# A graph layer on one core: batches of edges six tiles apart, ranks over 128 rows, stacked mean parts, and a changed seam between two stages

## The edit

Five things are changed together. A batch now holds tiles s, s+6 and s+12 of the chunk instead of three neighbours, so that flags, ranks and splits are indexed by (tile of the batch, bucket, batch) and the rank's matmuls read whole runs; the last matmul of a rank takes 128 rows of `first_b` (the rows past 44 are zero) instead of 44. The number of loaded row blocks stays 129 pairs. The last columns of x alternate between two buffers in SBUF and PSUM, with the next column's transposes ahead of the column's products. The first loads of sorted rows, and the one-hot work on them, no longer wait for the last of x's columns and for the clearing of the tables. In the steps the means are split before they are transposed, for two steps at once; high and low lie side by side, so one transpose gives 128 rows and each product with the weights takes both; the weights' high part lies twice, one over the other, and the low part over zeros. That leaves 8 matmuls of 12 in a step.

```diff
-            sp.wait_ge(s_pre, COLS + 1)
             sp.wait_ge(s_zero_super, 2 * 16)
...
             super_turn(0)
-            sp.dma_start(w1e_raw, w1[DIM:DIM + FEAT, :]).then_inc(s_w2, 16)
+            sp.wait_ge(s_pre, COLS + 1)
+            for half in range(2):
+                sp.dma_start(w1e_raw[half * FEAT:(half + 1) * FEAT, :], w1[DIM:DIM + FEAT, :]).then_inc(s_w2, 16)
...
-            save_pre(COLS - X_LAST - 1)
-            for d in range(COLS - X_LAST, COLS):
-                save_xt(d)
-                save_pre(d)
+            for n in range(X_LAST):
+                d = COLS - X_LAST + n
+                save_xt(d, (n + 1) % 2, others=1)
+                save_pre(d - 1, n % 2)
+            save_pre(COLS - 1, X_LAST % 2)
...
             def rank(c):
-                rows = rank_p.rearrange("p (n t) -> p n t", t=BT)
-                hots = in_bucket[:, bass.ds(c * BIN, BIN)].rearrange("p (n t) -> p n t", t=BT)
-                nc.tensor.matmul(rank_p, tri[:, :], in_bucket[:, bass.ds(c * BIN, BIN)], start=True, stop=False)
-                for earlier in range(1, BT):
-                    nc.tensor.matmul(rows[:, :, earlier:BT], ones[:, :], hots[:, :, 0:BT - earlier],
+                hots = in_bucket[:, bass.ds(c * BIN, BIN)]
+                nc.tensor.matmul(rank_p, tri[:, :], hots, start=True, stop=False)
+                for t in range(1, BT):
+                    nc.tensor.matmul(rank_p[:, t * TILE_BIN:BIN], ones[:, :], hots[:, 0:(BT - t) * TILE_BIN],
                                      start=False, stop=False)
-                begin = first_b[0:CHUNKS, :, 0:BUCKETS].rearrange("c s b -> c b s").unsqueeze(3).to_broadcast(
-                    [CHUNKS, BUCKETS, CB, BT])
-                nc.tensor.matmul(rank_p.rearrange("p (b s t) -> p b s t", s=CB, t=BT),
-                                 group_size[0:CHUNKS, bass.ds(c, 1)].to_broadcast([CHUNKS, P]), begin,
+                begin = first_b[:, :, :].rearrange("c b s -> c (b s)").unsqueeze(1).to_broadcast([P, BT, TILE_BIN])
+                nc.tensor.matmul(rank_p.rearrange("p (t n) -> p t n", t=BT),
+                                 group_size[:, bass.ds(c, 1)].to_broadcast([P, P]), begin,
                                  start=False, stop=True).then_inc(s_rank_p, 1)
...
-            chunk(CHUNKS - 1, TURNS, 1, ranks=False)
-            for d in range(CHUNKS, CHUNKS + X_LAST):
-                pe.wait_ge(s_x[d % TURN], d // TURN * 32 + 32)
-                transpose_x(d + X_FIRST, x_stage[d % TURN][0:NP, :])
-                first_layer_x(d + X_FIRST)
+            chunk(CHUNKS - 1, TURNS, 1, ranks=False, alone=False)
+            pe.wait_ge(s_pay, BATCHES - 2 + PSUM_FREE)
+            pe.sem_inc(s_added, SUP_FREE)
+            for n in range(X_LAST):
+                d = COLS - X_LAST + n
+                a = (d - X_FIRST) % TURN
+                pe.wait_ge(s_x[a], (d - X_FIRST) // TURN * 32 + 32)
+                transpose_x(d, x_stage[a][0:NP, :], (n + 1) % 2)
+                first_layer_x(d - 1, n % 2, others=min(n, 1))
+            first_layer_x(COLS - 1, X_LAST % 2, others=1)
...
-            pe.sem_inc(s_added, SUP_FREE)
             pe.wait_ge(s_where_in, 16)
...
             def transpose_means(g, b):
-                pe.wait_ge(s_aggt_lo, g + 1)
+                if g >= 2:
+                    pe.wait_ge(s_aggt, g - 1)
+                pe.wait_ge(s_mean_lo, g // 2 + 1)
                 for c in range(2):
-                    at = (g * 2 + c) * FEAT
-                    last = nc.tensor.transpose(aggt_p[b][:, c * NP:(c + 1) * NP], means[0:NP, at:at + FEAT],
-                                               ident[0:NP, 0:NP])
+                    both = mean_parts[g // 2 % 2][0:NP, g % 2 * 2 + c, :, :].rearrange("p s f -> p (s f)")
+                    last = nc.tensor.transpose(aggt_p[b][:, c * NP:(c + 1) * NP], both.bitcast(F32), ident[0:NP, 0:NP])
...
             def first_layer_edges(g, b):
...
-                    for w_part, part in ((0, 0), (1, 0), (0, 1)):
-                        last = nc.tensor.matmul(h_p[b][:, at:at + NW], w1er[w_part][:, k * P:(k + 1) * P],
-                                                aggt[b][part][:, :], start=(w_part == part == 0), stop=(part == 1))
+                    nc.tensor.matmul(h_p[b][:, at:at + NW], w1er[0][:, k * P:(k + 1) * P], aggt[b][:, :],
+                                     start=True, stop=False)
+                    last = nc.tensor.matmul(h_p[b][:, at:at + NW], w1er[1][:, k * P:(k + 1) * P], aggt[b][:, :],
+                                            start=False, stop=True)
...
-                    nc.vector.tensor_scalar(hots[:, h:h + HALF_C, b, :],
-                                            bucket.rearrange("p (c t) -> p c t", t=CT)[:, h:h + HALF_C, :], float(b), None,
-                                            ALU.is_equal).then_inc(s_bucket, 1)
+                    nc.vector.tensor_scalar(hots[:, h * BT:(h + HALF_C) * BT, b, :],
+                                            bucket.rearrange("p (n s) -> p n s", s=CB)[:, h * BT:(h + HALF_C) * BT, :],
+                                            float(b), None, ALU.is_equal).then_inc(s_bucket, 1)
...
+            def plane(a, part, h):
+                return attr_buf[a][:, part, :, 0:FEAT].rearrange("p (t s) f -> p t s f", s=CB)[
+                    :, :, h * HALF_S:(h + 1) * HALF_S, :]
...
-            def low_means(g, b):
-                dve.wait_ge(s_aggt, g + 1)
-                nc.vector.tensor_tensor(aggt[b][1][:, :], aggt_p[b], aggt[b][0][:, :].bitcast(F32),
-                                        ALU.subtract).then_inc(s_aggt_lo, 1)
+            def split_means(q):
+                b, n = q % 2, min(4, COLS - q * 4)
+                if q >= 2:
+                    dve.wait_ge(s_aggt_p, 2 * q - 2 + PAIR)
+                whole = means[0:NP, q * 4 * FEAT:(q * 4 + n) * FEAT].rearrange("p (c f) -> p c f", f=FEAT)
+                high, low = mean_parts[b][0:NP, 0:n, 0, :], mean_parts[b][0:NP, 0:n, 1, :]
+                nc.vector.tensor_copy(high, whole).then_inc(s_mean_hi, 1)
+                dve.wait_ge(s_mean_hi, q + 1)
+                nc.vector.tensor_tensor(low, whole, high.bitcast(F32), ALU.subtract).then_inc(s_mean_lo, 1)
```

More of the change, by code:

```diff
@@ L41 @@
 BATCHES = CHUNKS * CB
-HALF_T = CT // 2
+HALF_S = CB // 2
 HALF_C = CHUNKS // 2
@@ L54 @@
 GROW = SLOTS * PART
-SUPERS = (-(-(FULL + 1) // BT) * MOST_GROUPS + BUCKETS * (P - 1)) // P
+LAST_EDGES = [sum(P if t < FULL - (CHUNKS - 1) * CT else PART_ROWS if t == FULL - (CHUNKS - 1) * CT else 0
+                  for t in range(s, CT, CB)) for s in range(CB)]
+MOST_ROWS = (CHUNKS - 1) * CB * MOST_GROUPS + sum((n + BUCKETS * (GROUP - 1)) // GROUP for n in LAST_EDGES)
+SUPERS = (MOST_ROWS + BUCKETS * (P - 1)) // P
 SUPER_PAIRS = -(-SUPERS // 2)
@@ L78 @@
 BIN = BUCKETS * CT
+TILE_BIN = BUCKETS * CB
 BANK_COLS = 512 // ROW
@@ L152, in build @@
         w1x = edge_sb("w1x", [P, KX, HID])
-        xt = edge_sb("xt", [P, KX, NP])
+        xt = [edge_sb(f"xt{a}", [P, KX, NP]) for a in range(2)]
         u_col = edge_sb("u_col", [P, 1])
@@ L244, in build @@
         w2r = [sb(f"w2_{part}", [P, KH * DIM], F32R) for part in ("high", "low")]
-        w1er = [sb(f"w1e_{part}", [FEAT, HID], F32R) for part in ("high", "low")]
-        w1e_raw = sb("w1e_raw", [FEAT, HID])[:, :]
+        w1er = [sb(f"w1e_{part}", [P, HID], F32R) for part in ("high", "low")]
+        w1e_raw = sb("w1e_raw", [P, HID])[:, :]
         h_ctx = ExitStack()
@@ L253, in build @@
         means = sb("means", [P, COLS * FEAT])
-        aggt = [[sb(f"aggt{b}_{part}", [FEAT, NW], F32R) for part in ("high", "low")] for b in range(2)]
+        mean_parts = [sb(f"mean_parts{b}", [P, 2 * 2, 2, FEAT], F32R) for b in range(2)]
+        aggt = [sb(f"aggt{b}", [P, NW], F32R) for b in range(2)]
         h_r = [[sb(f"h{b}_{part}", [P, KH * NW], F32R) for part in ("high", "low")] for b in range(2)]
@@ L270, in build @@
                    for a in range(PSUM_BUFS)]
[L271 removed]
+        xt_p = [bank(6, KX * NP), bank(0, KX * NP)]
         rank_p = bank(6, BIN)
         bias_p = bank(5, KH)
[L274 removed]
+        pre_p = [bank(7, KH * NP), bank(1, KH * NP)]
         table_p = [bank(k, min(BANK_COLS, BUCKETS - k // 2 * BANK_COLS) * ROW) for k in range(BANKS)]
@@ L277, in build @@
         y_p = [bank(4 + b) for b in range(2)]
-        aggt_p = [bank(6 + b, NW)[0:FEAT, :] for b in range(2)]
+        aggt_p = [bank(6 + b, NW) for b in range(2)]
         s_fill = sem("s_fill")
@@ L338, in build @@
         s_aggt = sem("s_aggt")
-        s_aggt_lo = sem("s_aggt_lo")
+        s_mean_hi = sem("s_mean_hi")
+        s_mean_lo = sem("s_mean_lo")
         s_h_p = sem("s_h_p")
@@ L553, in _ @@
                     in_=payload[s][:, :], in_offset=None).then_inc(s_sent[s], 16)
-            pool.wait_ge(s_w2, 2 * 16)
+            pool.wait_ge(s_w2, 3 * 16)
             for high, whole in ((w1er[0], w1e_raw), (w2r[0], w2_raw)):
```

(90 more changed lines are left out.)

25 lines of the change are left out of this document (13 added, 12 removed).

## What the kernel has to compute

```python
sums = segment_sum(edge_attr, src, num_segments=6250)
counts = segment_sum(ones(100000), src, num_segments=6250)
agg = sums / maximum(counts, 1.0)[:, None]
combined = concatenate([x, agg, u[0] for every row], axis=1)   # 256 + 64 + 128 columns
h = relu(combined @ W1 + b1)                                   # 512
out = layernorm(x + h @ W2 + b2)                               # 256, eps 1e-5
```

## Baseline

| | |
|---|---|
| time, median of 3 runs | 889.62 us (888.85 to 890.66) |
| profiled execution: its time, its span | 888.79 us, 886.3 us |
| PE, DVE, ACT, POOL busy in the span | 89%, 81%, 55%, 46% |
| 70 to 470 us (sorting): PE, DVE, ACT, POOL busy | 375.8, 349.6, 230.9, 263.8 us; PE clock 1.00 |
| 470 to 512 us (its end): PE, DVE, ACT, POOL busy | 34.1, 12.2, 21.0, 17.4 us; PE clock 0.92 |
| 560 to 720 us (tables): PE, DVE, ACT, POOL busy | 139.6, 136.0, 83.4, 4.2 us; PE clock 1.00 |
| 770 to 886.3 us (steps): PE, DVE, ACT, POOL busy | 108.4, 84.8, 85.9, 85.0 us; PE clock 0.99 |
| low part of the hidden values, L578, on POOL | 50 times, 1264 ns |
| bias added to x, L569, on POOL | 50 times, 733 ns |
| the in-bucket flags, L953, on DVE | 50 in 8.69 us |
| attr_buf splits, L966 and L973, on DVE | 88 each, 749 and 745 ns |

### Its profile

How to read it: one execution, slowest core, us unless ns; L and a number is a source line. 1 busy time by engine, 2 the same in 40 slices (tenths; PEclk the granted TensorE clock), 3 DMA queues, 4 the chain that set the end, 5 groups by cost and what they waited for, 6 DMA issues and landing times.

```text
span 886.3 us, 32413 instructions
## 1 busy us (share of the span) xinstructions
PE 792.9 (89%) x11466; PEld 731.3 (83%) x11467; DVE 716.4 (81%) x2347; ACT 489.8 (55%) x998; POOL 410.9 (46%) x403
## 2 busy tenths in 40 slices
PE   4799979999999999999999768898988887999996
PEld 3688878888888888888889668888988887999995
DVE  8899979988888888888886068888889887487785
ACT  1355555555666555656655435555555553578775
POOL 3166646666666666666766220000001000587883
PEclk9999999999999999999999889999999999799999
DMA  8466766666655566655554288999997781011112
GB/s 193 136 182 183 165 167 188 179 193 193 204 178 176 183 186 198 203 189 175 184 183 158 71 287 254 281 284 280 275 281 229 224 250 38 13 59 47 59 51 67
DMA packets 169534, 156.17 MB, mean 176 GB/s; under 512 B 111428, under 2 KB 151493, under 8 KB 169370
## 3 DMA queue, kind: packets, MB, share of 16 engines
q1 hardware_dynamic: 152602, 102.20, 41.6%
q0 software_dynamic: 16896, 53.54, 16.9%
HBM read 95.34 MB, written 60.37 MB: 176 GB/s over the span
## 4 chain that ended last, share of the span: by engine, by line
PE 77%; DVE 12%; issue 5%; ACT 4%; DMA 1%; SPq 0%; ACTq 0%; DVEq 0%; POOL 0%; POOLq 0%
PE ps L797 28%; PE ps L854 22%; PE ps L730 9%; PE ps L906 8%; PE ps L890 5%; DVE perm L1058 4%; ACT payload L599 2%; DVE onehot L1153 2%; PE ps L784 1%; PE ps L780 1%; DVE attr_buf L966 1%; DVE attr_buf L973 1%; PE ps L747 1%; ACT pre L610 1%; PE ps L778 1%
## 5 line engine op out<-in xcount | busy, mean ns | idle before, releaser
L551 POOL DMA_INDIRECT sorted_rows<-payload,idx x264 | 300.5, 1138 | 187.7 <-ACT payload L599 104.8
L797 PE MATMUL ps<-attr_buf,perm 128*128 128x198 bf16 x3168 | 308.5, 253 | 24.2 <-ACT payload L599 15.3
L797 PEld LDWEIGHTS ps<-attr_buf,perm 128*128 128x128 bf16 x3168 | 285.1, 96 | 47.6 <-issue 46.5
L599 ACT CAST payload<-ps 128x792 bf16<-128x792 f32 x264 | 213.9, 833 | 195.5 <-PE ps L797 116.4
L1058 DVE TENSOR_SCALAR perm<-place_of,pos 128x512 bf16<-128x512 int16 x792 | 248.5, 372 | 42.8 <-PE ps L797 32.0
L1153 DVE TENSOR_SCALAR onehot<-node_of,sup 128x256 bf16<-128x256 int16 x903 | 194.5, 287 | 62.0 <-DMA sup<-sorted_rows 28.4
L854 PE MATMUL ps<-sup,onehot 128*128 128x65 bf16 x6192 | 201.9, 194 | 32.1 <-DVE onehot L1153 25.2
L854 PEld LDWEIGHTS ps<-sup,onehot 128*128 128x128 bf16 x6192 | 199.4, 98 | 34.7 <-issue 34.6
L655 ACT ACTIVATE apart<-node_of,sup 128x256 bf16<-128x256 int16 x129 | 65.5, 508 | 108.9 <-PE ps L854 103.2
L578 POOL TENSOR_TENSOR h_low<-pre,h_high 128x500 fp32r<-128x500 f32 x50 | 62.3, 1264 | 115.2 <-ACT pre L679 115.1
L730 PE MATMUL ps<-xt,w1x 128*128 128x125 f32 x800 | 102.7, 283 | 5.9 <-ACT xt L604 5.3
(11 more groups left out here) (145 smaller groups left out, 665.9 us busy)
## 6 DMA issues: line engine op xcount, KB each, us to landing
sup<-sorted_rows SPq DMA_DIRECT2D x129, 396.0 KB, 4.1
attr_buf<-in_edge_attr SPq DMA_DIRECT2D x43, 576.0 KB
xs<-in_x SPq DMA_DIRECT2D x10, 560.0 KB
out<-z SPq DMA_DIRECT2D x25, 224.0 KB
x_stage<-in_x SPq DMA_DIRECT2D x47, 112.0 KB
sorted_rows<-payload,idx POOLq DMA_INDIRECT x264
pre<-jump_d SPq DMA_DIRECT2D x1, 1560.0 KB
pre<-first_d SPq DMA_DIRECT2D x1, 780.0 KB
```

Source lines behind the costliest of these rows:

```text
L551: pool.indirect_dma_start(out=sorted_rows, out_offset=bass.IndirectOffsetOnAxis(ap=idx[:, n:n + 1], axis=0), in_=payload[s][:, :], in_offs ...
L599: nc.scalar.copy(payload[s][:, :].rearrange("p (r w) -> p r w", w=PART), slots_p[s % PSUM_BUFS]).then_inc(s_pay, 1)
L797: last = nc.tensor.matmul(slot_p[s % PSUM_BUFS][r].rearrange("p (h f) -> p h f", f=PLANE), places, parts[:, :, s * BT + t, :, 1], start=(t ...
```

## A guess before measuring

TensorE was taken to bound all three stages touched. Savings of 16 us in sorting, 8 at the seam, 13 in the steps and 2 in the first steps summed to 39 us, giving 851 us, range 840 to 865.

## Timing with the edit

Run time went down by 1.9%.

The changed kernel takes 871.59 us (870.50 to 873.65, 8 runs) against 888.99 us for the kernel before in the same runs: a ratio of 0.9805, with a 95% interval of 0.979 to 0.9821. The gain is 17.4 us where 39 were forecast, and the time lies above the range of 840 to 865. The profiled execution took 871.77 us, with a span of 870.0 us against 886.3.

The account below looks back on a forecast made before the run.

Parts of the forecast that it names:

- Sorting: Sorting stage: 128 rows throughout the rank save TensorE about 0.37 us for each of 44 chunks, 16 us.
- TensorE bounds all three stages the change touches: Sorting, seam and steps: TensorE was taken to set the time; the table stage itself should keep its time.
- whether VectorE had room: Sorting stage: VectorE, busy 349.6 of 400 us, was said to have room for TensorE's saving of 16 us.
- the empty 0.4 us: Around a rank's 44-row product: some 0.2 us empty on each side, where the array changes between 44 and 128 rows.
- Seam: From x's last columns to the tables: two buffers end TensorE's copy waits, sorted rows load while x finishes; 8 us.
- Steps: The 25 steps: eight edge products of 128 rows replace 12, a step falls from 4.83 to 4.3 us; 13 us.
- the 4.3 us: Time of a step: above TensorE's 4.1 us, given GpSimd's 4.0 us and an equally long sum, ReLU, low part chain.
- First steps and tables: After sorting and seam: the first steps gain 2 us more; the table stage keeps its time.
- The strongest way to the other side: Sorting: VectorE's shorter runs raise a split to 1.1 us, a chunk to about 11, time to about 895; slower: chance 0.03.

## Afterwards

### Why the direction was right and the size was not

**The main cause.** The change made the kernel 17.4 us faster, 888.99 to 871.59, through what it does behind the sorting stage: 8.0 us in the 25 steps of the last stage (a period of 4.54 us instead of 4.88), 6.1 us at the seam between sorting and tables, 1.4 us in the first means; 1.3 us in the table stage are no more than that stage varies between kernels. The sorting stage, from which 16 of the 39 us forecast were to come, kept its 445 us. With the scatters of the sorted rows running, most of its chunks (18 tiles of edges, 44 chunks) take 10.3 us in both kernels, and TensorE's saving turned into waiting. Shown: with the scatters left out of both kernels a chunk takes 9.57 us before and 9.16 after, and the two kernels lie 30.7 us apart (853.93 and 823.26) instead of 17.4. By which way the scatters hold the chunk is only partly shown.

**Sorting: 16 us forecast, 0.6 measured.** The step that failed is "TensorE bounds all three stages the change touches": in the sorting stage it doesn't. The size of TensorE's saving was right: 0.37 us a chunk forecast; 0.39 us at the rank in the traces, and 0.41 us a chunk without scatters (12.6 us over that stage, as in some early chunks something else holds both kernels). The path was wrong. The prediction asked whether VectorE had room, and gave GpSimd, busy 263.8 of 400 us, no place in this stage. In most chunks of the second half of the stage six issues of 1.40, 1.28, 1.28, 0.96, 0.96 and 0.96 us with 0.30 us between them make 8.3 to 8.4 us in a row, then 0.8 us pass until ScalarE's next copy, and 1.1 us until the first scatter of the next six: 10.3 us, in both kernels, with no matmul in the sum. A sign stood in the trace of before: in those chunks TensorE waited some 0.5 to 0.7 us for ScalarE's copy to empty a PSUM buffer, and an engine that waits in every period is unlikely to be the one that sets it. With the rank's last product put back on 44 rows the kernel took 868.98 us, no slower than with 128, and TensorE's wait was 0.77 us, between 0.51 before and 1.03 after. Scattering a quarter of each row's bytes left the chunk at 10.18 us, so it isn't the bytes; whether it is GpSimd's issue, or what comes with the number of scatters and rows, no run separates.

**Whence the rank's saving.** The prediction laid the empty 0.4 us to the array's change between 44 and 128 rows. With 44 rows and the new contiguous reads the way from the first product with the `ones` matrix in a rank to the first sorting product is 0.58 us; it was 0.77 before and is 0.38 with 128 rows. So 0.20 us are the rows, and 0.19 came with the contiguous views (the order of tiles). The Trainium skill, "TensorEngine Tiling (Array Packing)", Key Properties, says that a change of the tiling mode drains the engine; the 0.58 against 0.38 us, where only the rows differ, agrees.

**Seam: 8 us forecast, 6.1 measured.** The prediction counted on a second buffer to end TensorE's waits for copies of x, and on the loads of sorted rows leaving while x finishes. The second held: the loads of sorted rows left at 500.38 instead of 510.93 us and VectorE's one-hots ran under x's last products. The first did not wholly: TensorE still stood 2.26 us ahead of the last block of products, for a copy of x that stands in ScalarE's order behind the output of an earlier column. By the modelled end that column's products were done at 495.62 us, and ScalarE began its output at 498.65, after the last scatter's issue had ended at 497.42. A second part is TensorE's clock: after that wait it was granted 0.5 (1.2 GHz) from 500.1 to 503.5 us, and the last block of 32 products took 5.43 us. In the kernel with the rank's last product back on 44 rows, whose seam is the same code, the wait was 2.27 us, the clock stayed full, the block took 3.84 us and the seam 32.5 us instead of 34.4.

**Steps: 13 us forecast, 8.0 measured.** The prediction took a step of 4.3 us: 4.1 us that TensorE needs, and 4.0 us of work for GpSimd. The edge products took 1.02 us instead of 1.59, about as forecast (0.95), and TensorE's own 4.1 us was about right: its wait for the low part is 9.8 us in a stretch of 98 us, so 0.45 of each 4.54 us, which leaves 4.09. What failed is the 4.3 us, in which nothing stood for the stores of the result rows (z). With GpSimd's bias additions all made ahead, the step stayed at 4.52 us. VectorE waited 12.0 us in the steps for stores to free a buffer of z (3.4 before), and in its order the next step's sums, the ReLU and the low part come behind that. A third buffer of z took these waits away and gave 4.40 us, so the stores were 0.14 of the 0.24 us missed. The rest of TensorE's wait, 7.7 us, was still for the low part, and GpSimd for its part waited 12.2 us for the ReLU: the latency of sum, ReLU and low part, which the prediction named beside GpSimd's work. What shortens that wasn't tried. One more forecast quantity was off: the mean period of before is 4.88 us, not the 4.83 of the one step that was read.

**First steps and tables.** 1.4 us against 2 in the first means; 1.3 us in the table stage where none were expected. The 1.3 us can't be laid to the change: with two other edits that leave the table stage's work alone, the third buffer and the 44 rows, it took 229.8 and 230.0 us, against 228.9 in the changed kernel and 230.2 before.

**The strongest way to the other side** was that VectorE's shorter runs would raise a split from 0.75 to 1.1 us and the time to 895. They stayed at 749 and 745 ns, and 50 flag operations at 8.70 us after 8.69.

**What stays open.** ScalarE's copy that opens GpSimd's row of six issues, and VectorE's one-hot beside it, wait for TensorE's signal that a chunk's second batch is sorted. In the changed kernel's chunk at 301 us the second, third and fourth batch are done at 304.18, 305.27 and 306.37 us by the modelled ends, but the trace records their signals at 306.63, 306.75 and 306.88, and the copy starts at 306.65. (The copy also waits for a scatter of the chunk before, whose landing is recorded by 300.56 us.) So the second batch's signal comes 2.4 us late, in before 2.0 us; without scatters it is recorded 0.01 us behind the modelled end in each of the 39 chunks from the fourth to the 42nd, in both kernels. The scatters thus delay the signal, and what delays it there is not shown. It is not simply the end of GpSimd's sixth issue: of these 39 chunks of the changed kernel the copy starts 0.7 to 0.95 us behind that end in 19, and ahead of it in 17. Nor are 10.3 us the least that a chunk with scatters can take: in the kernel with the third buffer of z nine chunk periods took 9.1 to 9.3 us. Its sorting stage was 6.2 us shorter than the changed kernel's, that of the kernel with the 44 rows 3.6 us, for no reason found, so a few us in this stage between two kernels can't be read as an effect.

### What to carry to other kernels

Before a saving on the busiest engine is counted, look for its waits in the period: TensorE at 94% busy (375.8 of 400 us) still waited about half a microsecond in most chunks, and the scatters, with GpSimd and ScalarE at 66% and 58%, held the pace. Add up such a row of work from issue to issue, with the gaps between the issues and the handovers, since busy shares leave these out, and leave the suspect out in both kernels to see whether it counts. And where a stage is shortened, count the buffers behind it: the faster step met its own stores (3.4 to 12.0 us of waiting) with two buffers and not with three.

### What the runs showed of the hardware

- With GpSimd's scatters running, TensorE's signal for a finished batch is recorded 2.0 us (before) and 2.4 us (after) behind the modelled end of its matmuls in most chunks of the second half, and 0.01 us without scatters; the lateness grew by just what TensorE came earlier.
- A scatter's issue cost does not follow its bytes: 1.40 and 1.28 us for rows of 792 and of 198 columns. Within one turn of the full rows it goes from 1.40 to 0.96 us.
- GpSimd's fp32 additions and VectorE's one-hots went one for one where they met: 43 of each between 660 and 689 us, 761 ns a one-hot instead of 281. The 50 additions made the table stage 23 us longer (229 to 252); moving this work into time in which GpSimd is idle made the kernel 18 us slower. The Trainium skill, "SBUF — State Buffer", Who interferes with whom, says that VectorE and GpSimd share a pair of ports under an exclusive lock; the one-for-one pace agrees with it, and no run here separates the lock from other causes.
- Leaving the scatters out also made VectorE's placement tiles cheaper, 374 to 345 ns each between 100 and 420 us.
